# A recommendation network on one core: bias as a matrix row, high and low parts folded into one tile, ReLU in PSUM, quarter copies, fewer first row numbers, an earlier wide sum, and an early start of landed tiles

### What does this kernel compute?

```python
emb = emb_tables[table_ids, cat_features]            # 26 tables of 12500 x 64, batch 2048
emb_flat = jnp.transpose(emb, (1, 0, 2)).reshape(2048, 26 * 64)
x = jnp.concatenate([numerical_features, emb_flat], axis=1)      # 2048 x (13 + 1664)
linear_out = jax.nn.relu(x @ w_wide + b_wide)
h = x
for w, b in ((w0, b0), (w1, b1), (w2, b2), (w3, b3)):            # widths 1024, 1024, 512, 256
    h = jax.nn.relu(h @ w + b)
return jax.nn.sigmoid(h @ w4 + b4 + linear_out)
```

### What does the change do?

Layer 0's bias b0 becomes a fourteenth row of the numerical weights beside an input row of ones (16 rows are moved instead of 13). After layer 0 ScalarE writes the ReLU straight from PSUM as high part, and VectorE computes max(sum, 0) minus the high part in one instruction. In layer 1 from the fifth tile on, and in layer 2, the ReLU is written back into PSUM and split from there. The wide sum and the last terms are folded: the upper 64 partitions are added to the lower 64, the high part of the result goes to partitions 0 to 63 of one tile and the low part to 64 to 127, so that one matmul with ones does what two did. The last group's four quarter copies are made by ScalarE into x_h and by VectorE into last_x. The first row numbers are computed for 8 columns instead of 64. In the last unit the wide matmul stands inside layer 2, and the two matmuls of its ReLU ahead of layer 3; between units the logit matmul comes after the fifth output tile of the next unit. The first input tile of each group q >= 1 waits for x_h alone, multiplies four output tiles by x_h with both halves of the weights, and only then waits for x_l. The diff, cut:

```diff
+ROWS = 16
...
+AHEAD = 4
...
-        wide_h = sb("wide_h", [P, UNIT], F32R)
-        wide_l = sb("wide_l", [P, UNIT], F32R)
+        upper = sb("upper", [P // 2, UNIT])
+        folded = sb("folded", [P // 2, UNIT])
+        wide_hl = sb("wide_hl", [P, UNIT], F32R)
+        relu_h = sb("relu_h", [1, UNIT], F32R)
+        relu_l = sb("relu_l", [1, UNIT], F32R)
...
+        def in_place(layer, m):
+            return layer == 2 or layer == 1 and m >= HS
+        def relued(u, n, layer, m):
+            return sums(u, n, layer, m) if in_place(layer, m) else h_f[:, m, 0:n]
...
-            eng.wait_ge(relu_done[t % 2], TILES // 2 * u + t // 2 + 1)
+            eng.wait_ge(relu_done[t % 2], (TILES - M0) // 2 * u + (t - M0) // 2 + 1)
         def wait_slot(eng, u, t, m):
-            if m < HS:
-                wait(eng, h_split, HALVED * u + t - m)
-                if t < M3:
-                    wait(eng, terms_split, u)
-            else:
-                eng.wait_ge(h_split, HALVED * u + t + 1 - HS)
+            eng.wait_ge(h_split, HALVED * u + t - m)
+            if FIRST[1] <= t < FIRST[1] + M3:
+                wait(eng, terms_split, u)
...
+        def placed(n, x):
+            return (turned[:, 0, 0:n].rearrange("p (b c i) -> p b c i", b=2, i=BLK),
+                    x.rearrange("p (c h i) -> p c h i", h=2, i=BLK))
...
-                    if q == QF:
-                        t6 = turned[:, 0, 0:n].rearrange("p (b c i) -> p b c i", b=2, i=BLK)
-                        x6 = last_x[:, 0:n].rearrange("p (c h i) -> p c h i", h=2, i=BLK)
-                        for h in range(2):
-                            for g in range(2):
-                                last = nc.scalar.copy(x6[64 * g:64 * g + 64, :, h, :], t6[64 * h:64 * h + 64, g, :, :])
-                        last.then_inc(last_placed, 1)
-                        act.wait_ge(last_placed, u + 1)
                     if q >= XS:
                         wait_used(act, u, kt - 2 * XS)
                     elif u > 0:
                         wait_used(act, u - 1, ST1 - 1)
-                    x = last_x[:, 0:n] if q == QF else turned[:, b, 0:n]
-                    nc.scalar.copy(x_h[:, q % XS, b, 0:n], x).then_inc(x_hi, 1)
+                    if q < QF:
+                        nc.scalar.copy(x_h[:, q % XS, b, 0:n], turned[:, b, 0:n]).then_inc(x_hi, 1)
+                    else:
+                        t6, x6 = placed(n, x_h[:, q % XS, 0, 0:n])
+                        for h in range(2):
+                            for g in range(2):
+                                last = nc.scalar.copy(x6[64 * g:64 * g + 64, :, h, :], t6[64 * h:64 * h + 64, g, :, :])
+                        last.then_inc(x_hi, 1)
...
-                    wait_slot(act, u, t0 + m, m)
-                    nc.scalar.activation(h_f[:, m % HS, 0:n], sums(u, n, layer, m), ACT.Relu,
+                    if not in_place(layer, m):
+                        wait_slot(act, u, t0 + m, m)
+                    nc.scalar.activation(relued(u, n, layer, m), sums(u, n, layer, m), ACT.Relu,
                                          bias=par[:, t0 + m:t0 + m + 1]).then_inc(relu_done[0], 1)
+                if layer == 0:
+                    for m in range(count):
+                        act.wait_ge(summed, TILES * u + place(u, 0, m) + 1)
+                        if u == 0 and m // 2 % 2:
+                            act.wait_ge(h_split, m - 1)
+                        nc.scalar.activation(dst[:, m, 0:n], sums(u, n, 0, m), ACT.Relu).then_inc(h_hi, 1)
+                    return
                 def hi(m):
                     wait_relu(act, u, t0 + m)
-                    nc.scalar.copy(dst[:, m, 0:n], h_f[:, m % HS, 0:n]).then_inc(h_hi, 1)
+                    nc.scalar.copy(dst[:, m, 0:n], relued(u, n, layer, m)).then_inc(h_hi, 1)
...
+            def fold(u, n, done, of):
+                wait(act, half_added, done)
+                nc.scalar.copy(upper[:, 0:n], of).then_inc(upper_here, 1)
+                if done % 2:
+                    act.wait_ge(linear_done, u + 1)
+                else:
+                    wait(act, logits_done, u)
+                act.wait_ge(half_added, done + 1)
+                nc.scalar.copy(wide_hl[0:P // 2, 0:n], folded[:, 0:n]).then_inc(half_hi, 1)
+            def relu_wide(u, n):
+                act.wait_ge(linear_done, u + 1)
+                wait(act, logits_read, u)
+                nc.scalar.activation(relu_w[:, 0:n], home(u, LINEAR)[0:1, 0:n], ACT.Relu,
+                                     bias=par[0:1, COL_BW:COL_BW + 1]).then_inc(wide_relu, 1)
...
-                wait(act, logits_done, u)
-                nc.scalar.copy(wide_h[:, 0:n], wide[:, 0:n]).then_inc(wide_hi, 1)
+                fold(u, n, 2 * u, wide[P // 2:, 0:n])
...
+                if not n_next:
+                    relu_wide(u, n)
+                    act.wait_ge(wide_relu, u + 1)
+                    nc.scalar.copy(relu_h[:, 0:n], relu_w[:, 0:n]).then_inc(linear_hi, 1)
                 evacuate(u, n, 2)
-                act.wait_ge(linear_done, u + 1)
-                wait(act, logits_read, u)
-                nc.scalar.activation(relu_w[:, 0:n], home(u, LINEAR)[0:1, 0:n], ACT.Relu,
-                                     bias=par[0:1, COL_BW:COL_BW + 1]).then_inc(wide_relu, 1)
                 if n_next:
+                    relu_wide(u, n)
                     evacuate(u, n, 3)
                     act.wait_ge(terms_added, M3 * (u + 1))
-                    nc.scalar.copy(wide_h[:, 0:n], h_f[:, 0, 0:n]).then_inc(terms_hi, 1)
+                    fold(u, n, 2 * u + 1, h_f[P // 2:, 0, 0:n])
                     for kt in range(1, WS):
                         split_w(u + 1, kt)
                     act.wait_ge(logits_read, u + 1)
                     sums = logit[:, 0:n]
                 else:
-                    act.wait_ge(wide_relu, u + 1)
-                    nc.scalar.copy(wide_h[0:1, 0:n], relu_w[:, 0:n]).then_inc(linear_hi, 1)
...
-            def row_numbers(part, cols, groups):
+            def row_numbers(part, cols, pieces):
                 nc.vector.tensor_scalar(wrap[:, cols], cat_in[:, cols], 0.0, float(VOCAB), ALU.is_lt, ALU.mult).then_inc(idx_step, 1)
                 dve.wait_ge(idx_step, 2 * part + 1)
-                for q in groups:
-                    of = slice(q * C0, (q + 1) * C0) if q < QF else slice(QF * C0, QF * C0 + C6)
+                for q, of in pieces:
...
+                    dve.wait_ge(rows_turned, KT0 * u + KT0)
+                    t6, x6 = placed(n, last_x[:, 0:n])
+                    for h in range(2):
+                        for g in range(2):
+                            last = nc.vector.tensor_copy(x6[64 * g:64 * g + 64, :, h, :], t6[64 * h:64 * h + 64, g, :, :])
+                    last.then_inc(last_placed, 1)
                     dve.wait_ge(last_placed, u + 1)
+                    dve.wait_ge(x_hi, KT0 * u + KT0)
+                    for of in halves(n):
+                        last = nc.vector.tensor_tensor(x_l[:, q % XS, 0, of], last_x[:, of], raw(x_h[:, q % XS, 0, of]), ALU.subtract)
+                    last.then_inc(x_split, 1)
                     add_wide(u, n, ADDS - 1, last_x, KT0 - 1)
-                    dve.wait_ge(x_hi, KT0 * u + KT0)
-                    nc.vector.tensor_tensor(x_l[:, q % XS, 0, 0:n], last_x[:, 0:n], raw(x_h[:, q % XS, 0, 0:n]),
-                                            ALU.subtract).then_inc(x_split, 1)
...
+            def fold(n, done, lower, ready):
+                dve.wait_ge(upper_here, done + 1)
+                wait(dve, half_hi, done)
+                nc.vector.tensor_tensor(folded[:, 0:n], lower, upper[:, 0:n], ALU.add).then_inc(half_added, 1)
+                dve.wait_ge(half_added, done + 1)
+                dve.wait_ge(half_hi, done + 1)
+                nc.vector.tensor_tensor(wide_hl[P // 2:, 0:n], folded[:, 0:n], raw(wide_hl[0:P // 2, 0:n]), ALU.subtract).then_inc(ready, 1)
...
-                    wait_slot(dve, u, t0 + m, m)
-                    nc.vector.tensor_scalar(h_f[:, m % HS, 0:n], sums(u, n, layer, m), par[:, t0 + m:t0 + m + 1], 0.0,
+                    if not in_place(layer, m):
+                        wait_slot(dve, u, t0 + m, m)
+                    nc.vector.tensor_scalar(relued(u, n, layer, m), sums(u, n, layer, m), par[:, t0 + m:t0 + m + 1], 0.0,
                                             ALU.add, ALU.max).then_inc(relu_done[1], 1)
+                if layer == 0:
+                    for m in range(len(banks[layer])):
+                        dve.wait_ge(h_hi, HALVED * u + m + 1)
+                        nc.vector.scalar_tensor_tensor(lo[:, m, 0:n], sums(u, n, 0, m), 0.0, raw(hi[:, m, 0:n]),
+                                                       ALU.max, ALU.subtract).then_inc(h_split, 1)
+                    return
                 def split(m):
                     dve.wait_ge(h_hi, HALVED * u + t0 + m + 1)
```

(142 more changed lines are left out.)

### Where does the old version spend its time?

The page is one execution under the profiler, slowest core; times in us unless marked ns, Lnnn a source line. Parts: engine busy times, 40 slices in busy tenths (PEclk is TensorE's granted clock), DMA queues, the critical chain, the costliest instruction groups (busy, mean ns, idle before and its releaser), DMA issues.

```text
span 638.2 us, 8885 instructions
## 1 busy us (share of the span) xinstructions
PE 595.1 (93%) x3184; PEld 529.5 (83%) x3184; DVE 265.5 (42%) x600; ACT 272.6 (43%) x420; POOL 406.6 (64%) x423
## 2 busy tenths in 40 slices
PE   0197999999999999899999999999999999999998
PEld 0197899999999999799998888888887888888885
DVE  6447779443425342263154341352244343150223
ACT  6156656633745432173345231462435243261323
POOL 6777777777777777777777777777777774000000
DMA  7759599899999587777775677766675576555500
GB/s 258 251 152 352 163 383 369 301 338 333 332 311 318 166 288 236 220 224 248 248 239 159 187 220 213 234 218 216 221 222 158 169 235 209 188 193 197 197 34 0
DMA packets 83113, 146.78 MB, mean 230 GB/s; under 512 B 14667, under 2 KB 15445, under 8 KB 83070
## 3 DMA queue, kind: packets, MB, share of 16 engines
q1 hardware_dynamic: 69604, 132.52, 60.5%
q0 software_dynamic: 13312, 13.66, 9.8%
q10 hardware_dynamic: 154, 0.04, 0.0%
HBM read 133.05 MB, written 13.12 MB: 229 GB/s over the span
## 4 chain that ended last, share of the span: by engine, by line
PE 58%; POOL 31%; issue 10%; DMA 1%; DVE 0%; ACT 0%; DVEq 0%
POOL rows L283 31%; PE bank L619 17%; PE bank L621 17%; PE bank L620 17%; PE bank L633 1%; PE bank L632 1%; PE bank L638 1%; DMA rows<-emb,idx 1%; PE bank L652 1%; PE bank L636 0%; DMA par<-params 0%; PE bank L687 0%; DVE x_l L486 0%; ACT prob L401 0%; PE bank L750 0%
## 5 line engine op out<-in xcount | busy, mean ns | idle before, releaser
L283 POOL DMA_INDIRECT rows<-emb,idx x416 | 405.0, 973 | 128.2 <-issue 126.5
L297 ACT CAST w_h<-w_in 128x1024 fp32r<-128x1024 f32 x125 | 129.2, 1047 | 179.0 <-DMA w_in<-w 63.3
L619 PE MATMUL bank<-x_h,w_h 128*128 128x512 f32 (+3 forms) x520 | 182.1, 350 | 8.6 <-DVE x_l L486 8.6
L620 PE MATMUL bank<-x_l,w_h 128*128 128x512 f32 (+3 forms) x520 | 181.6, 349 | 0.0
L621 PE MATMUL bank<-x_h,w_l 128*128 128x512 f32 (+3 forms) x520 | 181.5, 349 | 0.0
L619 PEld LDWEIGHTS bank<-x_h,w_h 128*128 128x128 f32 x520 | 99.1, 191 | 19.4 <-DVE x_l L486 9.6
L619 PE MATMUL bank<-even_h,w_h 128*128 128x512 f32 (+3 forms) x310 | 108.0, 349 | 0.4 <-DVE w_l L451 0.3
L621 PE MATMUL bank<-even_h,w_l 128*128 128x512 f32 (+3 forms) x310 | 107.7, 348 | 0.0
L620 PE MATMUL bank<-even_l,w_h 128*128 128x512 f32 (+3 forms) x310 | 107.7, 347 | 0.0
L620 PEld LDWEIGHTS bank<-x_l,w_h 128*128 128x128 f32 x520 | 99.1, 191 | 9.7
L621 PEld LDWEIGHTS bank<-x_h,w_l 128*128 128x128 f32 x520 | 99.1, 190 | 9.6
(11 more groups left out here) (80 smaller groups left out, 487.1 us busy)
## 6 DMA issues: line engine op xcount, KB each, us to landing
w_l<-lo_kept SPq DMA_DIRECT2D x200, 256.0 KB, 3.5
w_in<-w0e SPq DMA_DIRECT2D x130, 256.0 KB, 4.9
w_in<-w SPq DMA_DIRECT2D x120, 256.0 KB, 4.3
lo_kept<-w_l SPq DMA_DIRECT2D x25, 512.0 KB, 6.2
rows<-emb,idx POOLq DMA_INDIRECT x416, 3.5
h_f<-w SPq DMA_DIRECT2D x1, 512.0 KB, 4.9
h_f<-w0n SPq DMA_DIRECT2D x1, 308.0 KB
num_in<-num_t SPq DMA_DIRECT2D x2, 90.0 KB, 3.6
```

The costliest lines, as they stand in the source:

```text
L283: pool.indirect_dma_start(rows[q][:, c, :], None, emb, bass.IndirectOffsetOnAxis(ap=idx[:, at:at + 1], axis=0)).then_inc(rows_here[q], 16)
L297: nc.scalar.copy(w_h[:, s, :], w_in[:, s, :]).then_inc(w_hi, 1)
L619: nc.tensor.matmul(dst, wh[:, cols], xh, start=False, stop=False, skip_group_check=shared)
L620: nc.tensor.matmul(dst, wh[:, cols], xl, start=False, stop=False, skip_group_check=shared)
```

### How long did it take before?

| what | before |
|---|---|
| time, median of 3 runs (lowest to highest) | 641.38 us (638.5 to 643.19) |
| time of the profiled execution | 639.97 us |
| its span | 638.2 us |
| PE (TensorE) busy | 595.1 us, 93%, 3184 matmuls |
| DVE (VectorE) busy | 265.5 us, 42%, 600 instructions |
| ACT (ScalarE) busy | 272.6 us, 43%, 420 instructions |
| POOL (GpSimd) busy | 406.6 us, 64%, of it 405.0 us in 416 gathers |
| PE's waits for x_l: before its first matmul; later | 30.2 us; 8.6 us in 4 waits |
| chain that ended last, by engine | PE 58%, POOL 31%, issue 10%, DMA 1% |

### Faster or slower?

The edit saved 0.51% of the run time.

The changed kernel takes 637.46 us (median of 12 runs, 635.95 to 640.25) against 641.26 us for the kernel before (12 runs beside it, 638.5 to 645.21). The ratio is 0.9949, 95% interval 0.9931 to 0.9968, that is 3.3 us (2.1 to 4.4) less. The span of its profiled execution is 634.2 us against 638.2 us.

What follows compares the result with a forecast made beforehand. GpSimd's gathers were taken to bound the kernel until about 266 us, then TensorE without gaps. Terms of 0.7, 1.1, 0.3 and 0.5 us sum to 2.6 us of 641.38, so 638.8 us, range 635.0 to 641.6 us.

Steps and rivals of the forecast that it cites:

- Two bounds, gathers and then TensorE: Whole kernel: GpSimd's gathers, one every 1.25 us, bound it until about 266 us; from there TensorE has no gap.
- The early start: In the last wait for rows, the tile starts at x_h instead of x_l, hiding the subtraction: about 0.7 us less.
- Five matmuls fewer: Behind the last wait, folding removes two matmuls in unit three, two in four, one in five: 1.1 us less.
- the moved logit matmuls: Two logit matmuls moved away from the end refill a slot that the wide ones leave; no gain was counted.
- Earlier gathers by fewer first row numbers: At the start, first row numbers cover 8 columns instead of 64, so gathers begin some 0.3 us earlier.
- Gathers less disturbed by VectorE: VectorE's reads move to PSUM and disturb gathers less: 0.5 us less, added as a guess.
- The slower way, waits at the change of unit for the longer fold: TensorE waits 1 to 2 us at each of four unit changes, copies delay rows: about 645 us; slower by over 1%, 0.04.

### Why was the prediction right, and where it was mis-sized?

The prediction said 638.8 us, 2.6 us less than 641.38, within 1%; the kernel measured 637.46 us, and 3.3 us less (2.1 to 4.4) by the ratio. The size of the gain came out, but partly by luck: two terms were too high by 0.5 us together, and the one called a guess was too low by about 0.7 us.

**The main cause of the measured gain** is that the gathers, which bound the kernel until its last wait for rows near 266 us, arrive sooner: by 1.26 us on average over six traces, against 0.86 us for five matmuls fewer and 0.72 us for the early start. The bias row lets VectorE take layer 0's low part from PSUM in one instruction, and later ReLUs stay in PSUM too. A gather beside a VectorE instruction with two SBUF operands took 1.005 to 1.014 us on average, any other 0.944 us, and the first 201 gathers had some 17 fewer such neighbours. In the two traces compared the 201st gather came 2.42 us earlier; over six traces, three of each sort, 1.26 us. With all ReLUs sent through SBUF again and everything else kept, the kernel was back at 0.9992 (0.9975 to 1.0008) of the time before, where the changed kernel is at 0.9949. With 24 additions put in, in two blocks of twelve, gathers took 1.01 to 1.28 us beside the second block when both operands were in SBUF, two of six took 1.14 us beside the first, and those that began beside the additions took 0.94 us when one operand was in PSUM.

The Trainium skill bears on this: "SBUF — State Buffer", section "Who interferes with whom", says that a VectorE instruction with two SBUF inputs contends with a GpSimd instruction that reads SBUF, and one with at most one SBUF input outside the two-port modes does not. The traces agree: the gathers, which read their row numbers from SBUF, were stretched beside the first form and not beside the second. It also says, in "SBUF: two separate sides", that whichever starts first has the shared ports for its whole instruction and the other is blocked fully. For a gather that comes second the traces agree: of 475 that began at least 0.10 us behind the start of such a VectorE instruction, 472 were stretched, and they ended 0.81 to 0.85 us after it, whatever its length. For a VectorE instruction that comes second they do not: three additions that met a gather took 0.06 us longer, not the 0.94 us of the gather, and there the measurement decides.

**Two bounds, gathers and then TensorE.** Right. In both kernels TensorE was busy 144.00 of 144.00 us in the fourth unit, and the 4.0 us between the spans are 2.42 us of earlier gathers, 0.72 us of earlier start and 0.86 us behind it, all on this chain.

**The early start, forecast at 0.7 us.** Right: 0.72 us between the traces, and 0.73 us between the changed kernel (1.32 us from landing to TensorE) and the one with the early start alone undone (2.05 us).

**Five matmuls fewer, forecast at 1.1 us, and the moved logit matmuls, forecast at nothing.** The count was right (1664 and 1659 matmuls from the last wait to the end), the gain 0.86 us. The two logit matmuls moved away from the end had filled a wait: before, the last products followed them; now TensorE waits there for ScalarE's ReLU, and from the end of layer 3's last matmul to the logits it takes 0.76 us where the two matmuls and their step took 0.55. That gives 0.2 us back. The fold was not undone by itself; its part is read from the count and the length of the stretches.

**Earlier gathers by fewer first row numbers, forecast at 0.3 us.** Too high: 0.07 us (3.93 to 3.86). The two steps went from 0.30 and 0.32 us to 0.24 and 0.30 us with an eighth of the columns, so most of such a short instruction does not depend on its columns.

**Gathers less disturbed by VectorE, forecast at 0.5 us, "a guess".** This was the mis-sized term: about 1.2 us, and 2.42 less 0.07 us in the traces compared. The profile before held what was needed for more than a guess: the mean gather took 973 ns where an undisturbed one takes 944, 0.03 us times 201 is 6 us of stretching on the path, and about a quarter of it (1.5 and 1.6 us in the two traces of the kernel before) comes from the subtractions that the change moves.

**The slower way, waits at the change of unit for the longer fold.** It did not come: no wait of TensorE at a change of unit is in the changed kernel, where the logit matmul stands behind a fifth output tile of the next unit. That this place is the reason is not shown, as no run moved it back.

### What carries over to other kernels?

While GpSimd issues gathers on the critical path, take VectorE's second operand from PSUM where it lies there anyway: twelve additions took no longer so (6.26 and 7.87 us against 6.45 and 7.88 us), and gathers beside them were not stretched. Before pricing such a move, multiply the excess of the mean gather over its minimum by the number of gathers on the path: this is the most that can be won (6 us here), and the share is what lies behind the instructions that move. And compare more than one trace of each kernel before a shift of one or two microseconds at one place is believed: here one program moved there by 0.95 us on its own.

### What did the runs show of the hardware?

A gather took 0.94 us in 1,986 of 1,988 cases with no VectorE instruction of two SBUF operands beside it, and 0.965 us or more in 46% of the others (620 of 1,340), up to 1.47 us. The order of starts decides: a gather that begins 0.10 us or more behind such an instruction is held from about 0.13 us after its own start until that instruction ends, so the stretch is what is left of the instruction at that point (472 of 475 gathers, ended 0.81 to 0.85 us after it). Where a gather began 0.02 to 0.04 us behind an addition, the addition took 0.55 to 0.56 us instead of 0.49 us and the gather its 0.94 us.

The second trace of the kernel before shows how else the time varies: its last wait ended 0.77 us earlier than in the first (265.64 and 266.41 us), yet its span was 0.7 us longer. Right behind this wait, which had lasted 2.9 us, its granted TensorE clock was 0.50 (1.2 GHz) from 267 to 270 us, and nine matmuls of 448 columns took 0.34 to 0.37 us instead of 0.20 us: about 1.5 us, the difference between 373.3 and 371.8 us from the last wait to the end. The first trace had waited 3.15 us at the same place and kept a clock of 1.00, so the wait alone does not decide it.
